# Router logits of the condition as rows, logits turned by transposes, and the last block's sums in two banks

**Trace summary.** The page is one execution under the profiler, slowest core; times in us unless marked ns, Lnnn a source line. Parts: engine busy times, 40 slices in busy tenths (PEclk is TensorE's granted clock), DMA queues, the critical chain, the costliest instruction groups (busy, mean ns, idle before and its releaser), DMA issues.

```text
span 97.9 us, 1324 instructions
## 1 busy us (share of the span) xinstructions
PE 92.1 (94%) x414; PEld 71.6 (73%) x414; DVE 73.1 (75%) x129; ACT 67.8 (69%) x119; POOL 44.4 (45%) x46
## 2 busy tenths in 40 slices
PE   4699999999999999999999999999999999999960
PEld 3358666876788788788878787888888887878740
DVE  1269689999646999867398978699696987699630
ACT  1483467775999767765978777877787778877600
POOL 2026996696004999683414432505505233405500
PEclk9999999999999999999999999999999999999999
DMA  2899700000000000028985665665665657400203
GB/s 38 247 272 411 304 13 0 7 0 0 0 0 0 3 0 0 3 73 295 302 320 192 223 194 188 174 192 194 184 192 178 201 177 232 169 0 18 89 0 107
DMA packets 6965, 12.72 MB, mean 130 GB/s; under 512 B 784, under 2 KB 1296, under 8 KB 6960
## 3 DMA queue, kind: packets, MB, share of 16 engines
q1 hardware_dynamic: 6384, 11.83, 36.8%
q10 hardware_dynamic: 576, 0.82, 2.7%
HBM read 11.53 MB, written 1.11 MB: 129 GB/s over the span
## 4 chain that ended last, share of the span: by engine, by line
PE 86%; POOL 4%; DMA 3%; DVE 2%; ACT 1%; issue 0%; DVEq 0%
PE acc_ps L561 12%; PE acc_ps L562 11%; PE acc_ps L563 11%; PE up_ps L561 11%; PE up_ps L563 10%; PE up_ps L562 10%; DMA first<-first_rows 3%; PE misc_ps L561 3%; PE misc_ps L563 3%; PE misc_ps L562 3%; PE misc_ps L566 2%; POOL x_lo L496 2%; POOL down_lo L496 2%; PE acc_ps L571 1%; PE acc_ps L581 1%; PE misc_ps L667 1%
## 5 line engine op out<-in xcount | busy, mean ns | idle before, releaser
L496 POOL TENSOR_TENSOR hid_lo<-hidden,hid_hi 128x512 fp32r<-128x512 f32 x20 | 25.8, 1294 | 39.7 <-ACT hid_hi L262 39.7
L561 PE MATMUL up_ps<-x_hi,up_hi 128*128 128x512 f32 x50 | 20.9, 419 | 0.0
L563 PE MATMUL up_ps<-x_hi,up_lo 128*128 128x512 f32 x50 | 19.7, 393 | 0.0
L562 PE MATMUL up_ps<-x_lo,up_hi 128*128 128x512 f32 x50 | 19.6, 391 | 0.0
L561 PE MATMUL acc_ps<-hid_hi,down_hi 128*128 128x512 f32 x48 | 19.2, 399 | 0.2 <-POOL down_lo L496 0.2
L562 PE MATMUL acc_ps<-hid_lo,down_hi 128*128 128x512 f32 x48 | 19.0, 396 | 0.0
L563 PE MATMUL acc_ps<-hid_hi,down_lo 128*128 128x512 f32 x48 | 18.9, 394 | 0.0
L262 ACT ACTIVATE hid_hi<-hidden 128x512 fp32r<-128x512 f32 x28 | 17.5, 624 | 1.0 <-DVE hidden L342 1.0
L329 ACT ACTIVATE up_ps<-up_ps 128x512 f32<-128x512 f32 x20 | 11.6, 582 | 5.9 <-PE up_ps L563 5.9
L342 DVE TENSOR_TENSOR hidden<-activated,up_ps 128x512 f32<-128x512 f32 x16 | 10.9, 684 | 5.4 <-ACT activated L290 3.3
L290 ACT ACTIVATE activated<-up_ps 128x512 f32<-128x512 f32 x16 | 9.5, 595 | 7.6 <-PE up_ps L563 5.8
(11 more groups left out here) (107 smaller groups left out, 129.3 us busy)
## 6 DMA issues: line engine op xcount, KB each, us to landing
gate_wide<-gate_dram SPq DMA_DIRECT2D x32, 256.0 KB, 3.3
outT<-xy SPq DMA_DIRECT2D x3, 256.0 KB, 3.3
x<-xT ACTq DMA_DIRECT2D x2, 256.0 KB, 5.8
up_w<-w_up SPq DMA_DIRECT2D x2, 256.0 KB, 6.4
x<-xT SPq DMA_DIRECT2D x2, 256.0 KB, 7.3
up_w<-w_up SPq DMA_DIRECT2D x1, 512.0 KB, 7.3
down_w<-w_down SPq DMA_DIRECT2D x1, 512.0 KB, 8.1
down_w<-w_down SPq DMA_DIRECT2D x1, 256.0 KB, 7.1
```

Source lines behind the costliest of these rows:

```text
L496: return nc.gpsimd.tensor_tensor(out, full, upper, ALU.subtract)
L561: nc.tensor.matmul(out, w_hi, v_hi, start=first, stop=False)
L562: nc.tensor.matmul(out, w_hi, v_lo, start=False, stop=False)
L563: return nc.tensor.matmul(out, w_lo, v_hi, start=False, stop=last)
```

**Starting point.**

| what | before |
|---|---|
| median of 3 runs | 100.54 us (100.09 to 101.64) |
| profiled execution, own time | 100.11 us |
| profiled execution, span | 97.9 us |
| TensorE (PE) busy | 92.1 us, 94% of the span |
| VectorE (DVE) busy | 73.1 us, 75% |
| ScalarE (ACT) busy | 67.8 us, 69% |
| GpSimd (POOL) busy | 44.4 us, 45% |
| granted TensorE clock over the span | 1.0 |
| share of TensorE in the chain that ended last | 86% |

**Computes.**

```python
scale = 1 / sqrt(128); ys = cond * scale                      # first layer: modulated linear
d = rsqrt((ys * ys) @ (weight * weight) + 1e-8)
x1 = x + ((x * ys[:, None, :]) @ weight) * d[:, None, :]
...
x_flat = x1.reshape(2048, 128); t_flat = cond repeated for the 32 tokens of its batch
shared = sum over 2 experts of (silu(x_flat @ s_w1.T) * (x_flat @ s_w3.T)) @ s_w2.T, / 2
s = sigmoid(concat([x_flat, t_flat]) @ W_router.T)            # 2048 tokens x 8 experts
top 2 of s + router_bias; gates = s of the two, divided by their sum
routed = sum over 8 experts of (gelu(x_flat @ r_w1[e].T) @ r_w2[e].T) * gates[:, e]
out = x1 + (shared + routed) / 4
```

**Modification.**

- The condition's logits are now made as rows: four products, one for each block, of a zero-padded copy of the condition's router weights (`router_cond`, made by GpSimd) with the 16 conditions of the block. They replace 16 small products, the spreading product and two copies on VectorE.
- The condition's rows are added to the tokens' rows while these are copied out of PSUM, on VectorE, in place of ScalarE's copy.
- Four transposes turn the rows, in place of four products with a stacked identity that also added the high and low halves. ScalarE copies the turned low half out, and VectorE adds the two halves.
- `WARM_AFTER`, the number of products of zeros that follow the condition's logits, goes from 1 to 4.
- The down products of the last block go in halves of 256 tokens, each half into a bank of its own, the second half one chunk behind the first; VectorE takes each half when it is finished.

```diff
-WARM_AFTER = 1
+WARM_AFTER = 4
...
-        small = sb("small", [128, 4 * E + 256 + NB * E])
+        small = sb("small", [128, 4 * E + 128])
...
+        router_cond = sb("router_cond", [C, PAD + 2 * NB * E])
...
+        last_ps = [acc_ps[:, (NB - 1) % 2, 0:HALF], acc_ps[:, NB % 2, 0:HALF]]
...  ScalarE
-                if n == TURN_AFTER - 1:
-                    act.wait_ge(logit_mm, 1)
-                    copy(logit[:], logit_rows_ps[0:2 * NB * E, :]).then_inc(logit_done, 1)
                 if n == TURN_AFTER:
+                    act.wait_ge(logit_turned, 1)
+                    copy(low_logit[:], logit_ps[:, :, 1, :]).then_inc(low_logit_done, 1)
                     act.wait_ge(full_logit_done, 1)
...  VectorE
-            dve.wait_ge(batch_logit_mm, 1)
-            nc.vector.tensor_copy(batch_logit[:], batch_logit_ps).then_inc(batch_logit_done, 1)
+            dve.wait_ge(cond_rows_mm, 1)
+            nc.vector.tensor_copy(cond_rows[:], cond_rows_ps).then_inc(cond_rows_done, 1)
...
+                if n == TURN_AFTER:
+                    dve.wait_ge(logit_mm, 1)
+                    dve.wait_ge(cond_rows_done, 1)
+                    nc.vector.tensor_tensor(by_batch(logit[:]), by_batch(logit_rows_ps[0:2 * NB * E, :]),
+                                            batches(cond_rows, 0, BPB), ALU.add).then_inc(logit_done, 1)
...
-                if n == 0:
-                    dve.wait_ge(cond_logit_mm, 1)
-                    nc.vector.tensor_copy(cond_logit[:], cond_logit_ps).then_inc(cond_logit_done, 1)
...
-                    nc.vector.tensor_tensor(full_logit[:], logit_ps, cond_logit[:], ALU.add).then_inc(full_logit_done, 1)
+                    dve.wait_ge(low_logit_done, 1)
+                    nc.vector.tensor_tensor(by_block(full_logit[:]).rearrange("p b t e -> p t b e"),
+                                            logit_ps[:, :, 0, :].rearrange("p t (b e) -> p t b e", e=E),
+                                            low_logit[:].rearrange("p t (b e) -> p t b e", e=E), ALU.add).then_inc(full_logit_done, 1)
...
-            dve.wait_ge(down_done, NS + E * NB)
             for h in range(2):
-                nc.vector.scalar_tensor_tensor(result[:, last_half(h)], acc_ps[:, (NB - 1) % 2, half(h)], 0.25,
+                dve.wait_ge(last_down, h + 1)
+                nc.vector.scalar_tensor_tensor(result[:, last_half(h)], last_ps[h], 0.25,
                                                partial[:, last_half(h)], ALU.mult, ALU.add).then_inc(acc_taken, 1)
...  GpSimd, after up_low(0)
+            pool.wait_ge(in_small, 16)
+            pool.wait_ge(router_zero, 1)
+            nc.gpsimd.tensor_copy(router_cond[:, PAD:PAD + E], router_w[:, E:2 * E]).then_inc(router_cond_done, 1)
...  TensorE
-            for t in range(TILES):
-                last = nc.tensor.matmul(batch_logit_ps[:, t, :], cond[:, bass.ts(t, BPT)], router_w[:, E:2 * E],
-                                        start=True, stop=True)
-            last.then_inc(batch_logit_mm, 1)
+            pe.wait_ge(router_cond_done, 1)
+            for b in range(NB):
+                last = nc.tensor.matmul(cond_rows_ps, router_cond[:, bass.ds(PAD - E * b, 2 * NB * E)],
+                                        cond[:, bass.ds(b * BPB, BPB)], start=b == 0, stop=b == NB - 1)
+            last.then_inc(cond_rows_mm, 1)
             keep_busy(WARM_AFTER)
...
-                pe.wait_ge(cond_logit_done, 1)
-                turned = logit_ps.rearrange("p (b t) e -> p t b e", t=TPB)
                 for t in range(TPB):
-                    last = nc.tensor.matmul(turned[:, t], logit[:, bass.ts(t, 128)], both_shares, start=True, stop=True)
+                    last = nc.tensor.transpose(logit_ps[:, t].rearrange("p h r -> p (h r)"), logit[:, bass.ts(t, 128)],
+                                               eye[0:2 * NB * E, 0:2 * NB * E])
...
-                if n == 0:
-
-                    pe.wait_ge(batch_logit_done, 1)
-                    nc.tensor.matmul(cond_logit_ps, own_batch, batch_logit[:], start=True, stop=True).then_inc(cond_logit_mm, 1)
...
+                if b == NB - 1:
+                    last_block_down(e)
+                    return
                 down(acc_ps[:, b % 2, :], bass.ds(SD + e * C, C), e % RING, e == 0, e == E - 1)
+
+            def last_half_down(h, e):
+
+                if h == 1 and e == 0:
+                    pe.wait_ge(acc_taken, 2 * NB - 1)
+                weights = bass.ds(SD + e * C, C)
+                last = three_passes(last_ps[h], down_hi[:, weights], down_lo[:, weights], hid_hi[:, e % RING, half(h)],
+                                    hid_lo[:, e % RING, half(h)], first=e == 0, last=e == E - 1)
+                if e == E - 1:
+                    last.then_inc(last_down, 1)
+
+            def last_block_down(e):
+
+                last_half_down(0, e)
+                if e > 0:
+                    last_half_down(1, e - 1)
+                if e == E - 1:
+                    last_half_down(1, e)
```

More of the change, by code:

```diff
@@ L107, in build @@
         eye = small[:, 4 * E:4 * E + 128]
-        own_batch = small[0:BPT, 4 * E + 128:4 * E + 256]
-        both_shares = small[0:2 * NB * E, 4 * E + 256:]
         router_both = sb("router_both", [C, PAD + 128], F32R)
         router_hi = sb("router_hi", [C, PAD + 128], F32R)
+        router_cond = sb("router_cond", [C, PAD + 2 * NB * E])
         ys = sb("ys", [C, BATCH])
@@ L126, in build @@
         x1_lo = sb("x1_lo", [C, N], F32R)
-        batch_logit = sb("batch_logit", [BPT, TILES, E])
-        cond_logit = sb("cond_logit", [128, TILES, E])
+        cond_rows = sb("cond_rows", [2 * NB * E, BPB])
         full_logit = sb("full_logit", [128, TILES, E])
+        low_logit = sb("low_logit", [128, TPB, NB * E])
         biased = sb("biased", [128, TILES, E])
@@ L160, in build @@
         demod_ps = up_ps[:, 2, 0:BATCH]
-        batch_logit_ps = misc_ps[0:BPT, 1, 0:TILES * E].rearrange("p (t e) -> p t e", e=E)
-        cond_logit_ps = misc_ps[:, 1, TILES * E:2 * TILES * E].rearrange("p (t e) -> p t e", e=E)
+        cond_rows_ps = misc_ps[0:2 * NB * E, 1, 0:BPB]
         logit_rows_ps = misc_ps[:, 0, :]
-        logit_ps = misc_ps[:, 1, 0:TILES * E].rearrange("p (t e) -> p t e", e=E)
+        logit_ps = misc_ps[:, 1, 0:2 * TILES * E].rearrange("p (t h r) -> p t h r", t=TPB, h=2)
         def chain_ps(at, count):
@@ L189, in build @@
             sem("mod_mm"), sem("scaled_done"), sem("x1_done"), sem("x1_hi_done"), sem("x1_lo_dve"), sem("x1_lo_pool"))
-        batch_logit_mm, batch_logit_done = sem("batch_logit_mm"), sem("batch_logit_done")
-        cond_logit_mm, cond_logit_done, logit_mm, logit_done, full_logit_done = (
-            sem("cond_logit_mm"), sem("cond_logit_done"), sem("logit_mm"), sem("logit_done"), sem("full_logit_done"))
+        router_cond_done, cond_rows_mm, cond_rows_done = sem("router_cond_done"), sem("cond_rows_mm"), sem("cond_rows_done")
+        logit_mm, logit_done, full_logit_done = sem("logit_mm"), sem("logit_done"), sem("full_logit_done")
+        low_logit_done = sem("low_logit_done")
         logit_turned, score_done, router_chain = sem("logit_turned"), sem("score_done"), sem("router_chain")
@@ L197, in build @@
         hi_done, lo_dve, lo_pool, down_done = sem("hi_done"), sem("lo_dve"), sem("lo_pool"), sem("down_done")
-        acc_taken, out_done = sem("acc_taken"), sem("out_done")
+        last_down, acc_taken, out_done = sem("last_down"), sem("acc_taken"), sem("out_done")
         SH = 2 * CH * C
@@ L452, in _ @@
                     dve.wait_ge(logit_turned, 1)
-                    dve.wait_ge(cond_logit_done, 1)
-                    nc.vector.tensor_tensor(full_logit[:], logit_ps, cond_logit[:], ALU.add).then_inc(full_logit_done, 1)
+                    dve.wait_ge(low_logit_done, 1)
+                    nc.vector.tensor_tensor(by_block(full_logit[:]).rearrange("p b t e -> p t b e"),
+                                            logit_ps[:, :, 0, :].rearrange("p t (b e) -> p t b e", e=E),
+                                            low_logit[:].rearrange("p t (b e) -> p t b e", e=E), ALU.add).then_inc(full_logit_done, 1)
                 gate_step(gates_last)
@@ L498, in _ @@
             nc.gpsimd.memset(eps[:], EPS).then_inc(eps_ready, 1)
+            nc.gpsimd.memset(router_cond[:], 0.0).then_inc(router_zero, 1)
             nc.gpsimd.memset(router_hi[:].bitcast(F32), 0.0)
@@ L523, in _ @@
             up_low(3)
-            pool.wait_ge(in_small, 16)
-            pool.wait_ge(router_zero, 1)
+            pool.wait_ge(router_zero, 2)
             for table in (router_hi, router_both):
@@ L683, in _ @@
                     if n + 1 == 3:
-                        pe.wait_ge(cond_logit_done, 1)
+                        pe.wait_ge(cond_rows_done, 1)
                     modulated(n + 1)
-                if n == 0:
-                    pe.wait_ge(batch_logit_done, 1)
```

(5 more changed lines are left out.)

**Forecast.** TensorE was taken to bound the kernel (86% of the chain that ended last). Terms -0.55 - 0.48 - 0.4 + 0.8 = -0.63 us from 100.54 us gave 99.9 us, 8 times in 10 between 99.1 and 100.9 us.

**Effect.** Change in run time: +3.0%.

The changed kernel took 103.25 us (median of 4, 103.01 to 103.71) against 100.83 us (median of 4, 100.09 to 101.64) for the kernel before: a ratio of 1.0298, with a 95% interval of 1.0254 to 1.0343. A comparison leaves out executions over 1.5% above the fastest of their kernel; where such executions are part of the question, single times are given.

The account below looks back on a forecast made before the run.

Parts of the forecast that it names:

- An outcome slower by over 2%: Whole kernel: slower by over 2% was given a chance of 0.04, within 2% 0.92, faster by over 2% 0.04.
- the start longer by 0.5 to 1.1 us: Start, ahead of chunk 0: the condition's products and three more products of zeros add 0.5 to 1.1 us.
- the condition's products: Start: 16 small products (0.95 us) become four, about 0.4 us, begun some 0.4 us later after GpSimd's copy.
- The three further zeros: Start: three more products of zeros cost 0.23 us each, or 0.44 us each at the first ones' rate.
- The slow rate through chunk 0: Start: strongest way to slower, TensorE's slow rate kept through chunk 0, 1.5 to 2 us more, so 101.7 us.
- The pause for GpSimd: Start: TensorE waits for GpSimd's copy, which can start only at 7.83 us; might keep the slow rate through chunk 0.
- The four transposes: Turn of the logits: four transposes, about 0.5 us, replace 8 products that held TensorE 1.07 us, so -0.55 us.
- VectorE's and ScalarE's work as slack: Whole kernel: VectorE or ScalarE work does not count while it stays in their slack.
- The product that spreads the condition's logits: This TensorE product goes and leaves the chain, -0.48 us.
- The second bank of the last block: Last block: the bank should be free, block 2 being taken well before the second half's first product.
- The end: End: the first take runs under the second half's products instead of after the last product, -0.4 us.

**Why the prediction was wrong.**

The forecast was 99.9 us, between 99.1 and 100.9 us, with the start 0.8 us longer and 1.4 us saved elsewhere. The time was 103.25 us. An outcome slower by over 2% had been given a chance of 0.04.

**The main cause is the start: TensorE stayed at its slow rate for some 3.4 us longer.** In the changed kernel the products of chunk 0 (the first shared chunk) ran at 0.43 us a pair until the granted clock rose at 12.70 us; in the kernel before it rose at 9.27 us, and they ran at 0.24 to 0.27 us. An estimate from these paces is that the late rise cost about 1.6 us. With the start of the change alone in the kernel before (the condition's part is left out of its gates), the median rose from 100.55 to 102.9 us. With TensorE's old start put back into the changed kernel, it took 101.58 us in place of 103.25 us.

By the two traces the changed kernel ended 2.6 us later: 2.54 us from the start, 0.41 us back for the spreading product, nothing net from the turn (0.61 us won, 0.60 us lost), 0.98 us lost in the last block and 0.46 us won behind it; the rest cancels within 0.1 us.

- *The step that failed: the forecast had the start longer by 0.5 to 1.1 us.* The changed kernel's chunk 0 ended 2.54 us later. A later landing of x is 0.36 us of it. The forecast had the condition's products about 0.15 us shorter in all (0.4 us in place of 0.95 us, begun 0.4 us later); pause and row products cost 0.22 us more than the old products, since the row products took 1.01 us and not 0.4 us. The three further zeros took 1.28 us, the upper bound that had been named. Missing from the sum was chunk 0 at the slow rate, 0.69 us (the rest of the estimated 1.6 us is in the zeros).
- *The slow rate through chunk 0 was named as the way to slower, at a cost of 1.5 to 2 us and a time of 101.7 us.* It was the right danger, and its size is near the 1.6 us estimated above. But the time was set on a sum that had other losses missing, and its chance was far too small. The pause for GpSimd, its reason in the forecast, is not shown to be the cause: with the pause filled by the 16 old products the rise was still late and the kernel took 104.3 us. The late rise was treated as a tail when it was the likeliest case: all four times of the changed kernel lie between 103.0 and 103.7 us.
- *The four transposes were to save 0.55 us.* TensorE's turn did fall by 0.61 us (1.00 to 0.39 us). It was not kept. The trace gives the reason: ScalarE's copy of the low half now stands ahead of the sigmoid's table load of 1.28 us, which used to run during the wait for the turn. The next chunk's activation begins 0.64 us later in relation to the turn, TensorE waits for it and once more for VectorE, and by 44 us it had lost 0.60 us again. The step that failed here was to count VectorE's and ScalarE's work as slack: the diff puts the copy ahead of the activation that needs the load, and what that delays was not followed. No run changed the turn alone. By the Trainium skill, ScalarE: Activation LUTs, "What ACT_TABLE_LOAD costs", a switch of tables costs about 1,283 ns plus a drain of about 1,380 ns; the trace agrees with the first (1.28 us) and shows no drain here, since the load begins 0.01 us after the copy has ended and the sigmoid 0.02 us after the load.
- *The product that spreads the condition's logits was to give 0.48 us.* Right: the changed kernel's lag fell by 0.41 us there (2.54 to 2.13 us).
- *The second bank of the last block was to be free.* It was not. TensorE waited 0.7 us for VectorE's take of block 2, whose sums lay in that bank. That sum was complete earlier, but on VectorE the take stands behind a routed step of the next block. The forecast stated the order and did not set the take (it began at 88.93 us in the kernel before) beside the products that would now need its bank by then. With the last block back in one bank, the changed kernel took 102.81 us, 0.4 us less by the medians (102.5 to 103.01 against 103.01 to 103.71 us), although the gain at the end goes with it.
- *The end was to save 0.4 us.* Right: from the last product to the end of the span it was 2.7 us in place of 3.2 us. Ahead of it the wait and the shorter products cost 0.98 us.

On the clock, the profile's stretches mislead here: they show a granted clock of 1.00 from 8 to 16 us in both kernels. The rows to read are the pace of the products and the time at which the trace's record of the clock begins. In the eleven traces it begins with full speed at 7.75 to 15.59 us, after TensorE had been at work since about 1.5 us. The Trainium skill says on the page TensorE: Matmul & The Clock Gate, Part 1, "the default state is throttled, and activity releases the throttle", and that the point of release varies, since what is watched does not start anew with the kernel. The traces agree with the first: the first four products of zeros took 2.07 us for 512 columns each in the kernel before, where the main loop has one every 0.23 us. No two traces here are of one kernel, so the second is not shown; the times of the kernel that only has the zeros ahead of the row products, 100.49 to 103.65 us, would fit it.

What stays open: why the rise was late. The link is that all five traced kernels with the wait for GpSimd's copy and the 8 row passes (four row products) ahead of the zeros have it, at 12.15 to 15.59 us, and none of the six others, at 7.75 to 9.27 us. Whether it is the row passes or the wait is not shown. With the pause filled by 32 short passes the rise was still late (104.3 us), which speaks against the pause being needed, but that kernel had more work of few columns too. The row passes without a wait were not tried in that place, and how often each kernel has the late rise is known from one trace each and from the times alone.

**What to carry to other kernels.**

At a start, price an edit by when TensorE's rate rises and not only by its products: read the pace of equal products before and after it. Work that waits for another engine and is not needed yet can go behind the first long chunk: with the row products there this kernel took 101.76 us in place of 103.25 us. More products of zeros can be pure cost: four of them took 2.0 us and the rate still had not risen, and with one in their place the kernel took 102.44 us. For a copy that is added on an engine "with slack", follow what stands behind it in the queue, a table load above all; and before sums get a second bank, find in the consumer's own order of work when the bank's former content is taken.

**What the runs showed of the hardware that was not expected.**

- The order of the same TensorE instructions at the start mattered: with the zeros ahead of the row products four executions took 100.49, 100.90, 102.78 and 103.65 us, with the zeros behind them 103.01 to 103.71 us.
- The granted clock in the profile's stretches read 1.00 while products ran at half the pace: 0.43 us against 0.24 us for a pair of 256 columns. The trace's record of the clock begins only at 12.70 us, with full speed, and a stretch without a record is shown as 1.00. The windows of the kernel after (stretch, us, PE busy (count), PEclk, DMA share, GB/s), one ahead of the rise and one behind it:

```profile
9.00:10.00 1.00, 1.00 (x4) 1.00 1.06 428
...
13.00:14.00 1.00, 1.00 (x6) 1.00 0.00 0
```

- 8 passes of 16 columns with weights of 64 columns took 1.01 us at the slow rate and 0.57 us at the fast one, more than 32 passes of 8 columns with weights of 4 (0.88 us at the slow rate).
